# Expert layer of a graph network: the hidden layer produced turned, with the first weight stationary

### What does this kernel compute?

```python
x_flat = x.reshape(-1, D_MODEL)                       # 3125 x 256, float32
gate_logits = x_flat @ Wg + bg + bias
topk_vals, topk_idx = jax.lax.top_k(gate_logits, TOP_K)   # TOP_K = 2
topk_w = jax.nn.softmax(topk_vals, axis=-1)
combine = (jax.nn.one_hot(topk_idx, NUM_EXPERTS, dtype=x.dtype) * topk_w[..., None]).sum(axis=1)
h = jax.nn.relu(jnp.einsum('td,edh->teh', x_flat, W1) + b1)   # 256 -> 512
y = jnp.einsum('teh,ehd->ted', h, W2) + b2                    # 512 -> 256
out = jnp.einsum('ted,te->td', y, combine)
```

### Which lines change?

The first product of a chunk is computed turned: four blocks of the first weight are the stationary operands, the turned rows are the moving operand with 128 columns, and the result comes out as hidden units by rows. VectorE copies the chunk's first weight (128x1024) to one of two buffers a chunk ahead. The bias is then one number per partition, which ScalarE adds in the relu, in four activations of 128x128 instead of one of 128x512. The four transposes of the result and VectorE's addition are gone. The first bias is no longer broadcast to 128 partitions; it is loaded as 32 rows of 128 and turned once by TensorE at the start of the gate stage.

```diff
@@ SyncE, gate stage
             for e in range(NE):
                 sp.dma_start(v1[:, e, :, :], T["L1_ffn_W1"][e]...).then_inc(w_in, 16)
                 sp.dma_start(v2[:, e, :, :], T["L1_ffn_W2"][e]...).then_inc(w_in, 16)
-                sp.dma_start(eb1[:, e, 0:HW], T["L1_ffn_b1"][e].partition_broadcast(P)).then_inc(w_in, 16)
-                sp.dma_start(eb1[:, e, HW:BST], T["L1_ffn_b2"][e].partition_broadcast(P)).then_inc(w_in, 16)
+                sp.dma_start(eb2[:, e, :], T["L1_ffn_b2"][e].partition_broadcast(P)).then_inc(w_in, 16)
+            sp.dma_start(b1r, T["L1_ffn_b1"].rearrange("e (j p) -> (e j) p", p=P)).then_inc(b1_in, 16)
             sp.wait_ge(S["gate_x_normalised"], NT)
@@ VectorE, gate stage
                     norm(XN[:, ds(i * OG * ROW + j * ROW, D)], i * OG + j).then_inc(S["gate_x_normalised"], 1)
+            dve.wait_ge(b1_turned, 1)
+            dve.tensor_copy(b1c, bank[4][:, 0:NE * HB])
             dve.wait_ge(S["tile_products"], 2 * NT + 2)
@@ VectorE, expert stage
+            def first_weights(d, s):
...
+                dve.wait_ge(S["chunk_first_products"], d + FREE)
+                dve.tensor_copy(wb[s].rearrange("p a b -> p (a b)"), WA[:, ds(w[0], 2 * HW)]).then_inc(S["chunk_w_copied"], 1)
+
+            first_weights(0, 0)
             for c, s, before, _, _ in chunks(dve):
...
-                dve.wait_ge(S["chunk_first_products"], c + READY)
-                dve.wait_ge(S["chunk_h_transposed"], c + FREE)
-                dve.tensor_tensor(hs[s], bank[2 + s][:, :], AGG[:, ds(b[-1], HW)], ALU.add).then_inc(S["chunk_first_biased"], 1)
+                if not (isinstance(c, int) and c == XCH - 1):
+                    first_weights(c + 1, 1 - s)
                 if not (isinstance(c, int) and c == 0):
                     out_bias(c - 1, 1 - s, before, b[0])
@@ ScalarE, expert stage
-                act.wait_ge(S["chunk_h_transposed"], c + READY)
+                act.wait_ge(S["chunk_first_products"], c + READY)
                 act.wait_ge(S["chunk_second_products"], c + FREE)
-                act.activation(hT[s].rearrange("p a b -> p (a b)"), bank[4 + s][:, :], ACT.Relu).then_inc(S["chunk_hT_copied"], 1)
+                for j in range(HB):
+                    ins = act.activation(hT[s][:, j, :], bank[2 + s][:, j * P:(j + 1) * P], ACT.Relu,
+                                         bias=AGG[:, ds(b[0] + (NE * D + j), 1)])
+                ins.then_inc(S["chunk_hT_ready"], 1)
@@ TensorE, gate stage
+            pe.wait_ge(b1_in, 16)
+            pe.transpose(bank[4][:, 0:NE * HB], b1r, ident[0:NE * HB, 0:NE * HB]).then_inc(b1_turned, 1)
             gate_T(0, 0)
@@ TensorE, expert stage
                 pe.wait_ge(S["chunk_xT_copied"], c + READY)
-                pe.wait_ge(S["chunk_first_biased"], c + FREE)
-                for k in range(2):
-                    mm = pe.matmul(bank[2 + s][:, :], xT[s][:, k, :], WA[:, ds(w[-1] + HW * k, HW)], start=(k == 0), stop=(k == 1))
+                pe.wait_ge(S["chunk_w_copied"], c + 1)
+                pe.wait_ge(S["chunk_hT_ready"], c + FREE)
+                for j in range(HB):
+                    for k in range(2):
+                        mm = pe.matmul(bank[2 + s][:, j * P:(j + 1) * P], wb[s][:, k, j * P:(j + 1) * P], xT[s][:, k, :],
+                                       start=(k == 0), stop=(k == 1))
                 mm.then_inc(S["chunk_first_products"], 1)
...
-                pe.wait_ge(S["chunk_first_biased"], c + READY)
-                pe.wait_ge(S["chunk_hT_copied"], c + FREE)
-                transpose(bank[4 + s], hs[s]).then_inc(S["chunk_h_transposed"], 1)
```

More of the change, by code:

```diff
@@ L54 @@
 WST = 2 * HW
-BST = HW + D
+HB = HW // P
 OG = 5
@@ L277, in program @@
         wT = RA[0:NE, 6400:6400 + GT * P]
-        hs = [RA[:, 1024 + 512 * s:1536 + 512 * s] for s in range(2)]
+        wb = [view(RA, 5136 + 1024 * s, (2, HW)) for s in range(2)]
         hT = [view(RA, 2048 + 512 * s, (4, P)) for s in range(2)]
@@ L296, in program @@
         wexp, bexp = TIL[0], TIL[1]
-        eb1 = view(AGG, 0, (NE, BST))
+        eb2 = view(AGG, 0, (NE, D))
+        b1c = AGG[:, NE * D:NE * D + NE * HB]
+        b1r = AGG[0:NE * HB, NE * D + NE * HB:NE * D + NE * HB + P]
         yr = [view(XN, 0, (NT, ROW)), view(RA, 0, (NT, D))]
@@ L309, in program @@
         w_in = sem("w_in")
+        b1_in, b1_turned = sem("b1_in"), sem("b1_turned")
         stored = sem("stored")
@@ L354, in program @@
             "gate_x_normalised gate_difference gate_exp chunk_x_transposed chunk_xT_copied "
-            "chunk_first_products chunk_first_biased chunk_h_transposed chunk_hT_copied "
+            "chunk_w_copied chunk_first_products chunk_hT_ready "
             "chunk_second_products chunk_output_ready output_ready").split()}
@@ L361, in program @@
                     "ffn_second_relu": 2, "kv1_v_copied": 1, "hall_copied_by_act": 1, "kv1_xT_copied": 2,
-                    "tile_x_loaded": 2, "tile_xT_copied": 2, "chunk_xT_copied": 2, "chunk_hT_copied": 2},
+                    "tile_x_loaded": 2, "tile_xT_copied": 2, "chunk_xT_copied": 2, "chunk_hT_ready": 2},
             "pe": {"kv_x_transposed": 2, "kv_products": 2, "kv_tile_summed": 2, "q_x_transposed": 2,
@@ L367, in program @@
                     "kv1_x_transposed": 2, "tile_x_transposed": 2, "tile_products": 2, "chunk_x_transposed": 2,
-                    "chunk_first_products": 2, "chunk_h_transposed": 2, "chunk_second_products": 2},
+                    "chunk_first_products": 2, "chunk_second_products": 2},
             "dve": {"kv_v_biased": 2, "kv_k_feature": 2, "q_feature_ready": 2, "q_normalised": 2, "q_added": 2,
@@ L371, in program @@
                     "ffn_bias_added": 1, "ffn_expert_added": 1, "kv1_k_scaled": 1, "hall_copied_by_dve": 1,
-                    "chunk_first_biased": 2, "chunk_output_ready": 2, "attn1_added": 2},
+                    "chunk_output_ready": 2, "attn1_added": 2},
         }
@@ L453, in _ @@
             sp.wait_ge(stored, 48)
-            sp.wait_ge(w_in, 16 * (25 + 7 * NE))
+            sp.wait_ge(w_in, 16 * (25 + 6 * NE))
             barrier()
@@ L994, in _ @@
             st.did(dve.tensor_scalar(wexp[:, 0:XCH], bank[1][:, 0:XCH], float(NE - 1), float(WST), ALU.min, ALU.mult))
-            st.did(dve.tensor_scalar(bexp[:, 0:XCH], bank[1][:, 0:XCH], float(NE - 1), float(BST), ALU.min, ALU.mult))
+            st.did(dve.tensor_scalar(bexp[:, 0:XCH], bank[1][:, 0:XCH], float(NE - 1), float(HB), ALU.min, ALU.mult))
             st.link(dve.memset(ipos, -1.0))
@@ L1024, in out_bias @@
                 dve.wait_ge(ys_stored[s], before * 16 + 16)
-                dve.tensor_tensor(yo[s], bank[6 + s][:, 0:D], AGG[:, ds(start + HW, D)], ALU.add).then_inc(S["chunk_output_ready"], 1)
+                dve.tensor_tensor(yo[s], bank[6 + s][:, 0:D], AGG[:, ds(start * (D // HB), D)], ALU.add).then_inc(S["chunk_output_ready"], 1)
+            def first_weights(d, s):
+                _, w = nc.values_load_multi_w_load_instructions(
+                    wexp[0:1, ds(d, 1)], engines=[mybir.EngineType.DVE], min_val=0, max_val=(NE - 1) * WST,
+                    skip_runtime_bounds_check_because="a minimum with the last expert's start bounds it")
+                dve.wait_ge(S["chunk_first_products"], d + FREE)
+                dve.tensor_copy(wb[s].rearrange("p a b -> p (a b)"), WA[:, ds(w[0], 2 * HW)]).then_inc(S["chunk_w_copied"], 1)
+            first_weights(0, 0)
             for c, s, before, _, _ in chunks(dve):
@@ L1029, in _ @@
                 _, b = nc.values_load_multi_w_load_instructions(
-                    bexp[0:1, ds(at, span)], engines=[mybir.EngineType.DVE], min_val=0, max_val=(NE - 1) * BST,
+                    bexp[0:1, ds(at, span)], engines=[mybir.EngineType.DVE], min_val=0, max_val=(NE - 1) * HB,
                     skip_runtime_bounds_check_because="a minimum with the last expert's start bounds it")
-                dve.wait_ge(S["chunk_first_products"], c + READY)
-                dve.wait_ge(S["chunk_h_transposed"], c + FREE)
-                dve.tensor_tensor(hs[s], bank[2 + s][:, :], AGG[:, ds(b[-1], HW)], ALU.add).then_inc(S["chunk_first_biased"], 1)
+                if not (isinstance(c, int) and c == XCH - 1):
+                    first_weights(c + 1, 1 - s)
                 if not (isinstance(c, int) and c == 0):
@@ L1275, in _ @@
             for c, s, _, _, _ in chunks(act):
+                _, b = nc.values_load_multi_w_load_instructions(
+                    bexp[0:1, ds(c, 1)], engines=[mybir.EngineType.Activation], min_val=0, max_val=(NE - 1) * HB,
+                    skip_runtime_bounds_check_because="a minimum with the last expert's start bounds it")
                 if not (isinstance(c, int) and c == XCH - 1):
                     x_T(c + 1, 1 - s)
-                act.wait_ge(S["chunk_h_transposed"], c + READY)
+                act.wait_ge(S["chunk_first_products"], c + READY)
```

(7 more changed lines are left out.)

### Where does the old version spend its time?

How to read it: one execution, slowest core, us unless ns; L and a number is a source line. 1 busy time by engine, 2 the same in 40 slices (tenths; PEclk the granted TensorE clock), 3 DMA queues, 4 the chain that set the end, 5 groups by cost and what they waited for, 6 DMA issues and landing times. The chain is left out here.

```text
span 3435.3 us, 50749 instructions
## 1 busy us (share of the span) xinstructions
PE 2751.1 (80%) x9903; PEld 1558.3 (45%) x9904; DVE 1766.8 (51%) x5727; ACT 1167.9 (34%) x2690; POOL 1295.6 (38%) x1368
## 2 busy tenths in 40 slices
PE   0894687777968888879999999899888778758990
PEld 0221344444644444446555565544444334346660
DVE  7999876666257767743212222333355555453222
ACT  1893465555235555512333323333200000021220
POOL 0003377777047777730000000000077777702215
PEclk9997799999889999989999999999977777758995
DMA  3001133334133333351000000122233333461213
GB/s 120 0 0 50 53 105 106 106 105 105 15 98 104 105 104 104 104 129 49 0 0 0 0 0 0 50 86 98 69 105 104 105 104 105 100 181 48 63 56 118
DMA packets 136135, 253.90 MB, mean 74 GB/s; under 512 B 25418, under 2 KB 89179, under 8 KB 135835
## 3 DMA queue, kind: packets, MB, share of 16 engines
q0 software_dynamic: 64992, 178.41, 19.5%
q1 hardware_dynamic: 71099, 74.99, 6.5%
HBM read 207.28 MB, written 46.02 MB: 74 GB/s over the span
## 5 line engine op out<-in xcount | busy, mean ns | idle before, releaser
L1414 PE MATMUL bank<-WA 128*128 128x256 f32 (+1 forms) x2496 | 922.4, 464 | 325.4 <-DVE WA L726 123.4
L503 POOL DMA_INDIRECT WA<-table,idxb x832 | 796.9, 958 | 702.9 <-DVE idxb L586 452.1
L503 POOL DMA_INDIRECT WA<-hall,idxb x416 | 394.7, 949 | 1109.4 <-DVE idxb L586 983.1
L1414 PEld LDWEIGHTS bank<-WA 128*128 128x128 f32 x2496 | 441.4, 213 | 755.6 <-DVE WA L726 418.6
L748 DVE TENSOR_TENSOR AGG<-AGG,bank 128x258 f32 (+1 forms) x832 | 350.4, 421 | 325.4 <-PE bank L1414 316.3
L1302 PE MATMUL bank<-RA 125*128 125x416 f16 x1600 | 394.0, 345 | 46.9 <-DVE RA L678 34.5
L726 DVE TENSOR_SCALAR WA<-iota,LOC 128x128 f32<-128x128 f32 x1248 | 386.9, 313 | 0.2
L748 DVE TENSOR_TENSOR X<-X,bank 128x256 f32 x416 | 175.2, 421 | 253.6 <-PE bank L1414 244.9
L1201 ACT ACTIVATE RA<-bank,sc 128x512 f32<-128x512 f32 (+1 forms) x224 | 163.6, 732 | 364.3 <-PE bank L1490 239.8
L1085 ACT ACTIVATE RA<-RA,WA,IDX 125x128 f16<-125x128 f16 x400 | 197.1, 493 | 208.5 <-PE bank L1302 138.8
L874 DVE SCALAR_TENSOR_TENSOR X<-bank,RA,X 128x256 f32 (+1 forms) x200 | 83.5, 478 | 355.6 <-PE bank L1508 355.6
(11 more groups left out here) (298 smaller groups left out, 3261.7 us busy)
## 6 DMA issues: line engine op xcount, KB each, us to landing
hall<-RA SPq DMA_DIRECT2D x24, 1024.0 KB, 4.4
WA<-table,idxb POOLq DMA_INDIRECT x832, 2.8
WA<-in_L_ffn_W SPq DMA_DIRECT2D x16, 512.0 KB
ys<-RA SPq DMA_DIRECT2D x56, 128.0 KB, 1.7
WA<-hall,idxb POOLq DMA_INDIRECT x416, 2.8
table<-XN SPq DMA_DIRECT2D x2, 3200.0 KB, 13.2
WA<-in_L_ffn_W SPq DMA_DIRECT2D x16, 256.0 KB
table<-XN SPq DMA_DIRECT2D x1, 3250.0 KB, 11.4
```

The source lines that it names most:

```text
L503: pool.indirect_dma_start(out=ring[:, s, 0:cols], out_offset=None, in_=table, in_offset=bass.IndirectOffsetOnAxis(ap=idxb[:, s:s + 1], axis=0)
L1414: pe.matmul(bank[banks[s % len(banks)]][:, 0:cols], hot[:, s % HOTS, :], ring[:, s, 0:cols], start=True, stop=True).then_inc(summed, 1)
```

### What were the times without the change?

| | us |
|---|---|
| Time, median of 3 runs (3430.51 to 3430.73) | 3430.72 |
| Span of the profiled execution | 3435.3 |
| TensorE (PE) busy | 2751.1 |
| VectorE (DVE) busy | 1766.8 |
| ScalarE (ACT) busy | 1167.9 |
| GpSimd (POOL) busy | 1295.6 |

### What was predicted before the run?

The prediction took TensorE to bound the expert stage and the queued bias load to hold back the gating: 3430.7 + 28 - 22 = 3436.7 us. It stated 3436.5 us, 8 in 10 between 3430 and 3443.

### Did it help?

New time over old: 1.0021, so close to no change.

The changed kernel took 3438.05 us (median of 13 runs, 3435.06 to 3439.8) against 3430.72 us before (13 runs, 3428.72 to 3432.6): 7.3 us more, ratio 1.0021, 95% interval 1.0013 to 1.0029. The span of the profiled execution is 3435.3 us, by chance the same as before, so the stretches have to be compared, not the spans.

What follows compares the result with a forecast made beforehand.

Steps and rivals of the forecast that it cites:

- two large terms: Whole kernel: 28 us added by the gate stage's late start, 22 us saved in the expert stage.
- a wash within 0.2%: Whole kernel: time within 0.2% of before, chance 0.53; faster 0.07, slower 0.40.
- The size of the wait: Gating: bias load queued behind 9.44 MB at 369 GB/s, TensorE starting near 3059 us instead of 3030.4, 28 us.
- That nearly all of the wait lands on the end: Gating, routing and experts follow one another, so nearly all of the 28 us adds to the kernel's time.
- The experts: Expert stage, TensorE the bound: four transposes (0.44 us) removed, 0.40 us less per chunk, 22 us over 56 chunks.
- VectorE's copy of the weights: Expert stage: it and ScalarE's four activations run a product ahead and should fit a chunk of 3.7 us.
- The sixteen short pieces: Expert stage, first product: sixteen pieces of 128 columns at 0.111 us each, 1.78 us against 1.72.
- The feared outcome: Expert stage: sixteen weight loads exposed, first product 3.04 us instead of 1.78, another 71 us, 3507 in all; no separate chance.

### Why was the prediction nearly right?

The prediction said 3436.5 us within 3430 to 3443, as the difference of two large terms, a gate stage that starts late and experts that get shorter. The time was 3438.05 us, and both terms are there. It called the outcome a wash within 0.2%; the measured ratio, 1.0021 with an interval from 1.0013 to 1.0029, lies just outside of that, on the slower side, which had been given a chance of 0.40.

**The main cause of the outcome** is the place of one small load. The first bias, 16 KB, was queued behind 9.4 MB of expert weights and second biases, and TensorE was made to wait for it ahead of the gate, which doesn't need it. The gate started 30.4 us after the first weight issue instead of 1.5, and the routing and the experts came 29 us later. With that load alone moved to the front of the queue the kernel took 3405.69 us, 23.8 us less than the kernel before (3429.51 us beside these runs); with the late load and its wait alone put into the kernel before, 3464.76 us, 35.3 us more.

**The size of the wait** was forecast from 9.44 MB in the queue at 369 GB/s, the rate of the gate stage before: 28 us (28.6 by its own working). It was 28.9 us (30.39 less 1.49). That the queue delivers in order was assumed. With the load issued first the gate started after 2.0 us, behind half of the weights after 17.0 us (and the kernel took 3423.65 us), and behind all of them after 30.4 us. From 4.7 to 9.4 MB ahead of the load the delay grew by 2.8 us per MB, and from there to 11.5 MB (in the kernel before with the load and its wait added) by 2.9, so it goes with the bytes. The Trainium skill, page "DMA: Bandwidth & Descriptors", section "Queues, rings and completion order", says that on each DMA engine the descriptors of a ring are consumed in ring order; these three starts (2.0, 17.0 and 30.4 us) agree with it.

**That nearly all of the wait lands on the end** of the kernel held. A gate stage that has to wait for its weights anyway could have hidden it, and did not: in the kernel before, 92.8 us passed from the first weight issue to the first expert product, and with the late load and its wait put into it the bias, behind all weights and biases, was turned after 36.2 us. The 35 us by which the gate started later there came back as 35.3 us of the whole time.

**The experts** were forecast 0.40 us shorter per chunk, 22 us in all, because TensorE is their bound and four transposes of 0.11 us go. Its own terms, 0.44 us of transposes less 0.06 us for the longer first product, give 0.38 us per chunk and 21.3 us. A chunk went from 4.12 to 3.73 us, and the stretch got 21.5 us shorter. With four transposes of zeros put back into every chunk, on which nothing waits, the chunk took 4.17 us and the kernel 3458.7 us: TensorE's time was the gain, not the shorter path from engine to engine. VectorE's copy of the weights (0.69 us) and ScalarE's four activations (1.15 us) fitted into a chunk, as forecast.

**The sixteen short pieces** of the first product were sized from eight such pieces of an earlier stage, 0.111 us each. They took 1.78 us for sixteen, as forecast, against 1.72 us for four long ones. The feared outcome, weight loads of 0.19 us each laid bare and 71 us more, did not come: a load has that length (0.197 us on average), but overlaps the matmuls and the other loads, sixteen of them in 1.97 us.

**The mis-sized part** is small: 0.9 us of the wait and 0.5 us of the experts, whose first two chunks ran with half the clock, the second one with a first product of 3.71 us where before it took 1.98. Both errors are on the same side and come near the 1.5 us by which the time lay above the forecast, so the hit doesn't rest on errors that cancelled.

### What carries over to other kernels?

A load that a later step needs must not be waited for by an earlier one: ask of each new wait what stands ahead of its transfer in the queue, in bytes, and divide by the rate at which the profile shows the queue moving. A small load belongs ahead of the large ones, which here turned 7 us lost into 24 us won. On an engine that is a stage's bound, count instructions by the pitch at which a run of them was seen, not by the length of one record: one of the short pieces here is recorded with 0.28 us, but sixteen of them took 1.78 us.

### What was not expected of the hardware?

The granted clock came back at another moment in each run. It was half (0.50, 1.2 of 2.4 GHz) through the gate stage, even while TensorE was shown busy without a gap (10.00 of 10 us from 3040 to 3050 us in the kernel before), and rose in the expert stage. The windows of the changed kernel, and then of the same kernel with the bias loaded first, give the busy time and instructions of PE, PEld, DVE, ACT and POOL, then the granted clock (PEclk), the DMA share and GB/s:

```profile
3147.00:3150.00 3.00, 2.45 (x11) 2.48 (x12) 0.51 (x1) 1.36 (x5) 1.02 (x1) 0.50 0.33 94
3150.00:3153.00 3.00, 3.00 (x17) 2.82 (x16) 0.00 (x0) 1.41 (x5) 0.94 (x1) 0.82 0.01 1
```

```profile
3114.00:3117.00 3.00, 2.93 (x13) 2.94 (x14) 0.00 (x0) 0.01 (x1) 2.39 (x3) 0.50 0.42 113
3117.00:3120.00 3.00, 2.35 (x19) 2.15 (x19) 0.69 (x1) 1.41 (x5) 2.24 (x3) 0.95 0.39 111
```

From the first expert product on (3142.70 and 3114.07) the rise came some 8 us later in the first and some 3 us later in the second, estimated from these windows. So the second chunk's first product took 3.71 us in one and 2.02 in the other, as the two chains show (start us, us, engine, tile, line, instructions):

```profile
3147.55 3.71 PE bank L1662 x16
```

```profile
3118.51 2.02 PE bank L1662 x16
```

The same expert program took 213.55 and 211.44 us. Each is one execution, and what sets the moment is not shown.
